# Attention scores from high and low parts of keys and queries, reciprocals spread by DMA, and another order at the seam

### What does this kernel compute?

```python
x = x + attention(layernorm(x), ctx)        # below
x = x + moe(layernorm(x))                   # 8 experts, FF 256, top 2, gelu

lat, ctx = layer_norm(latents), layer_norm(context)
q = heads(lat @ Wq);  k, v = heads(split(ctx @ Wkv))
k = concat([k1 * cos - k2 * sin, k2 * cos + k1 * sin])   # rope, on the keys alone
attn = softmax(clip(q @ k.T * DHEAD ** -0.5, -11, 11))
out = (attn @ v) @ Wo + bo
```

### Which lines change?

- Keys and queries of units 1 to 15 are stored as a rounded high part (ScalarE) and the rest (VectorE), both read as fp32r; a score is three products, high with high, high with low, low with high. Unit 0 keeps float32 scores.
- Rope's two sums go back into PSUM, and the parts are made from there.
- The reciprocals of batches 0 to 2 are stored to DRAM and read back, spread over the rows, by DMA; the last batch still uses TensorE.
- The weights' buffer has three half units in place of four, the attention's output ten tiles in place of eight; other buffers move.
- The routing is cut in three pieces (batches 0 and 1, 2, 3) in place of two; in the last unit the sums take both half sums, without the addition of rounds. Steps at the seam change places, and at the start the first context comes in two loads and the first latents and context are split straight out of PSUM.

```diff
-SPREAD_AT = (4, 5)
-PROJECT_AT = 6
-ROUTE_AT = (10, 11, 16)
+SPREAD_AT = (3, 5)
+PROJECT_AT = 7
+THIRD_AT = (5, 8)
+ROUTE_AT = (9, 10, 16)
-ROUTES = ((0, TT // 2), (TT // 2, TT))
+ROUTES = ((0, 2 * QT), (2 * QT, 3 * QT), (3 * QT, TT))
...
+            def spread_reciprocals(b):                                  # SyncE
+                heads = recips[b].rearrange("(g j) q -> j g q", j=GH)
+                sp.wait_ge(recip_done, b + 1)
+                for j in range(GH):
+                    sp.dma_start(heads[j], recip[32 * j:32 * j + G, :]).then_inc(recip_stored, 16)
+                sp.wait_ge(recip_stored, (b + 1) * GH * 16)
+                after(sp, y_done, b)
+                pairs = recips[b].rearrange("(p o) q -> o p q", o=2)
+                for odd in range(2):
+                    sp.dma_start(o_scaled[DH * odd:DH * odd + DH, :, :],
+                                 pairs[odd].partition_broadcast(DH)).then_inc(recip_spread, 16)
...
                 for kt in range(2 * r, 2 * r + 2):                      # TensorE, scores
-                    for half in range(2):
+                    terms = [(k_first[:, half, :], q_whole[:, half, :]) for half in range(2)]
+                    if n:
+                        terms = [(kp[:, n % 2, half, :].bitcast(F32R), qp[:, n % 2, half, :].bitcast(F32R))
+                                 for half in range(2) for kp, qp in ((k_hi, q_hi), (k_hi, q_lo), (k_lo, q_hi))]
+                    for i, (kp, qp) in enumerate(terms):
                         for h in range(GH):
                             rows = slice(32 * h, 32 * h + 32)
                             ins = mm(bank(h)[:, (kt % 2) * NQ:(kt % 2 + 1) * NQ],
-                                     k_rot[rows, n % 2, half, kt * P:(kt + 1) * P], q_sb[rows, n % 2, half, :],
-                                     start=(half == 0), stop=(half == 1))
+                                     kp[rows, kt * P:(kt + 1) * P], qp[rows, :],
+                                     start=(i == 0), stop=(i == len(terms) - 1))
...
             def slot(n):                                                # TensorE
                 if n:
                     weigh(n - 1)
-                if s == 1 and b:
-                    spread(b - 1, 0)
+                scores(n, 1)
                 if s == 3 and b:
                     project(b - 1)
-                scores(n, 1)
+                if s == 0 and b:
+                    sums(n - 2)
+                    sums(n - 1)
...
+            def keys_hi(n):                                             # ScalarE
+                after(act, scores_done, 2 * n - 2)
+                for half in range(2):
+                    act.wait_ge(k_turned, 2 * (n - 1) + half + 1)
+                    copy(k_hi[:, n % 2, half, :].bitcast(F32R), ps[KEY_P][:, half, :]).then_inc(k_hi_done, 1)
...
             def rotate_sum(n):                                          # VectorE
-                after(dve, scores_done, 2 * n - 2)
                 dve.wait_ge(k_sin, n)
                 dve.wait_ge(k_cos, n)
-                at, cos = k_rot[:, n % 2, :, :], ps[KEY_P]
-                v.tensor_tensor(at[:, 0, :], cos[:, 0, :], rope_s[:, 1, :], ALU.subtract).then_inc(k_turned, 1)
-                v.tensor_tensor(at[:, 1, :], cos[:, 1, :], rope_s[:, 0, :], ALU.add).then_inc(rope_done, 1)
+                at = ps[KEY_P]
+                v.tensor_tensor(at[:, 0, :], at[:, 0, :], rope_s[:, 1, :], ALU.subtract).then_inc(k_turned, 1)
+                v.tensor_tensor(at[:, 1, :], at[:, 1, :], rope_s[:, 0, :], ALU.add).then_inc(k_turned, 1)
+
+            def keys_lo(n):
+                after(dve, scores_done, 2 * n - 2)
+                for half in range(2):
+                    dve.wait_ge(k_hi_done, 2 * (n - 1) + half + 1)
+                    ins = v.tensor_tensor(k_lo[:, n % 2, half, :].bitcast(F32R), ps[KEY_P][:, half, :],
+                                          k_hi[:, n % 2, half, :], ALU.subtract)
+                ins.then_inc(rope_done, 1)
+
+            def queries_lo(n, at=QUERY_B):
+                dve.wait_ge(q_hi_done, n)
+                v.tensor_tensor(flat(q_lo[:, n % 2, :, :]).bitcast(F32R), bank(at), flat(q_hi[:, n % 2, :, :]),
+                                ALU.subtract).then_inc(q_done, 1)
...
             def slot(n):                                                # VectorE
                 if more:
+                    if n:
+                        queries_lo(n + 1)
                     rotate_sin(n + 1)
                     rotate_cos(n + 1)
-                if s == 1 and b:
+                    rotate_sum(n + 1)
+                    keys_lo(n + 1)
...
+                if s == 2 and b:
                     scale(b - 1, 0)
-                if more:
-                    rotate_sum(n + 1)
+                    scale(b - 1, 1)
```

More of the change, by code:

```diff
@@ L135 @@
 CLEAR_UNIT = 12
-SEL_UNIT = 15
+O_GROUPS = 5
 BIAS_UNIT = 4
@@ L163, in build @@
         x_parts = sb("x_parts", [P, 2, 2, NQ], F32R)
-        o_sb = sb("o_sb", [P, PAIRS, NQ])
+        o_sb = sb("o_sb", [P, 2 * O_GROUPS, NQ])
+        recips = nc.dram_tensor("recips", [B - 1, HEADS, NQ], F32, kind="Internal").ap()
         o_scaled = sb("o_scaled", [P, PAIRS, NQ])
@@ L292, in build @@
         k_turned = sem("k_turned")
+        k_hi_done = sem("k_hi_done")
+        q_hi_done = sem("q_hi_done")
+        q_first = sem("q_first")
+        in_head = sem("in_head")
         rope_done = sem("rope_done")
@@ L504, in sums, with spread @@
                     after(pe, resid_done, b)
[L505 to L508, removed]
+                if n < UNITS - 1:
+                    pe.wait_ge(ksum_done, n + 1)
+                    parts = [key_sum[:, n % 3, :, :]]
+                else:
+                    pe.wait_ge(half_done, 2 * UNITS)
+                    parts = [half_sum[:, r, :, :] for r in range(2)]
+                for i, part in enumerate(parts):
+                    for j in range(GH):
+                        ins = mm(bank(SUM_B)[32 * j:32 * j + 32, 0:NQ], sel_sum[:, g, :], part[:, j, :],
+                                 start=(g == 0), stop=(g == G - 1 and i == len(parts) - 1))
                 ins.then_inc(sums_done, 1)
-            def spread(b, k, banks=SPREAD_B):
+            def spread(k):
                 if k == 0:
                     pe.wait_ge(sel_done, 1)
-                    pe.wait_ge(recip_done, b + 1)
-                again = [j for j in range(k) if banks[j] == banks[k]]
+                    pe.wait_ge(recip_done, B)
+                    pe.wait_ge(logits_taken, 2)
+                    pe.wait_ge(hT_lo_done, 2)
+                again = [j for j in range(k) if SPREAD_LAST_B[j] == SPREAD_LAST_B[k]]
                 if again:
-                    pe.wait_ge(scaled_done, b * 4 + again[-1] + 1)
+                    pe.wait_ge(scaled_done, (B - 1) * 4 + again[-1] + 1)
                 for pair in (2 * k, 2 * k + 1):
-                    dst = bank(banks[k])[:, (pair % 2) * NQ:(pair % 2) * NQ + NQ]
+                    dst = bank(SPREAD_LAST_B[k])[:, (pair % 2) * NQ:(pair % 2) * NQ + NQ]
                     ins = mm(dst, sel_head[:, pair, :], recip_parts[:], start=True, stop=True)
@@ L594, in slot @@
                     route(0, 2)
-                if s in (1, 2) and b:
-                    spread(b - 1, s)
                 if n == 0:
-                    pe.wait_ge(q_done, 2)
+                    pe.wait_ge(q_done, 1)
                     queries(2)
@@ L628, in _ @@
             pe.wait_ge(in_first, 32)
[L629 to L632, removed]
+            for t in range(KT):
+                pe.wait_ge(norm0_done, t + 1)
+                turn(bank(0)[:, t * P:], [c_rows[:, t, :]])
+                ins = turn(bank(2)[:, t * P:], [c_rows[:, t, :]])
+            ins.then_inc(turned0, 1)
+            pe.wait_ge(norm0_done, KT + QT)
+            turn(bank(1), [x_rows[:, t, :] for t in range(QT)])
+            turn(bank(3), [x_rows[:, t, :] for t in range(QT)]).then_inc(turned0, 1)
             keep_warm(WARM[1], 7)
@@ L700, in _ @@
             weigh(UNITS - 1)
+            route(1, 0)
+            sums(UNITS - 2)
+            sums(UNITS - 1)
             pe.wait_ge(b2_done, 1)
@@ L707, in _ @@
                     up(n)
-                if n == PROJECT_AT + 1:
-                    project(B - 1)
                 if n == ROUTE_AT[2]:
-                    route(1, 2)
+                    route(2, 2)
+                if n == SPREAD_AT[1]:
+                    for i in (0, 1, 2):
+                        spread(i)
                 if n >= LAG:
                     down(n - LAG)
-                if n == 2:
-                    sums(UNITS - 2)
-                    sums(UNITS - 1)
                 if n == FT + 1:
                     spread_weights(E)
-                if n in SPREAD_AT:
-                    for k in (0, 1, 2) if n == SPREAD_AT[0] else (3,):
-                        spread(B - 1, k, SPREAD_LAST_B)
+                if n == SPREAD_AT[1]:
+                    spread(3)
```

(100 more changed lines are left out.)

179 lines of the change are left out of this document (107 added, 72 removed).

### What does the profiler show before the change?

How to read it: one execution, slowest core, us unless ns; L and a number is a source line. 1 busy time by engine, 2 the same in 40 slices (tenths; PEclk the granted TensorE clock), 3 DMA queues, 4 the chain that set the end, 5 groups by cost and what they waited for, 6 DMA issues and landing times.

```text
span 286.6 us, 6326 instructions
## 1 busy us (share of the span) xinstructions
PE 274.0 (96%) x2517; PEld 210.5 (73%) x2517; DVE 204.8 (71%) x362; ACT 163.9 (57%) x246; POOL 199.4 (70%) x153
## 2 busy tenths in 40 slices
PE   6798899999999999999999999999999999969994
PEld 6686677677777878676777877776886598858882
DVE  5899774968679493956996664899767577865543
ACT  1756976546566843554565156545526472867872
POOL 2357989879759574896596847729675874867882
PEclk9999999999999999999999999999999999999998
DMA  6990000000000000420000000000000000000101
GB/s 201 340 303 0 2 2 1 2 0 2 2 1 2 0 2 0 150 75 0 3 2 0 2 0 2 2 0 2 0 3 0 2 1 0 3 0 1 39 0 37
DMA packets 7613, 8.52 MB, mean 30 GB/s; under 512 B 912, under 2 KB 6432, under 8 KB 7328
## 3 DMA queue, kind: packets, MB, share of 16 engines
q1 hardware_dynamic: 7584, 8.12, 9.0%
HBM read 7.59 MB, written 0.52 MB: 28 GB/s over the span
## 4 chain that ended last, share of the span: by engine, by line
PE 49%; POOL 25%; issue 13%; DVE 5%; ACT 4%; DMA 1%; POOLq 1%; DVEq 0%; ACTq 0%
PE ps L474 14%; PE ps L493 13%; POOL w_split L1359 11%; POOL half_sum L1280 8%; PE ps L393 6%; PE ps L395 5%; PE ps L394 5%; POOL key_sum L1288 5%; PE ps L528 3%; PE ps L507 2%; POOL rstd L1270 2%; PE ps L399 1%; PE ps L521 1%; ACT e_buf L776 1%; DMA cT_all<-ctx_in 1%
## 5 line engine op out<-in xcount | busy, mean ns | idle before, releaser
L1280 POOL TENSOR_TENSOR half_sum<-e_buf 128x512 f32<-128x512 f32 x64 | 89.1, 1414 | 51.3 <-DVE e_buf L1002 51.1
L776 ACT ACTIVATE e_buf<-ps 128x1024 f32<-128x1024 f32 x64 | 63.8, 1027 | 64.2 <-PE ps L474 64.2
L1002 DVE TENSOR_SCALAR e_buf<-e_buf 128x1024 f32<-128x1024 f32 x64 | 60.7, 972 | 30.0 <-ACT e_buf L776 30.0
L474 PE MATMUL ps<-q_sb,k_rot 32*128 32x256 f32 x1024 | 64.5, 387 | 0.8 <-DVE k_rot L1201 0.8
L493 PE MATMUL ps<-e_buf,v_sb 128*64 128x256 f32 x512 | 58.8, 382 | 0.1
L474 PEld LDWEIGHTS ps<-q_sb,k_rot 32*128 32x128 f32 x1024 | 49.3, 184 | 12.7 <-issue 7.6
L493 PEld LDWEIGHTS ps<-e_buf,v_sb 128*64 128x64 f32 x512 | 35.8, 137 | 21.3 <-issue 5.5
L1359 POOL TENSOR_TENSOR w_split<-e_buf,w_split 128x512 fp32r<-128x512 f32 x31 | 39.7, 1293 | 11.5 <-ACT w_split L903 11.2
L1288 POOL TENSOR_TENSOR key_sum<-half_sum 128x512 f32<-128x512 f32 x32 | 44.5, 1411 | 1.3
L1214 DVE TENSOR_TENSOR e_buf<-e_buf,ps 128x512 f32<-128x512 f32 x32 | 21.5, 685 | 18.0 <-ACT e_buf L897 11.6
L897 ACT ACTIVATE e_buf<-ps,b_sb 128x512 f32<-128x512 f32 x32 | 21.9, 688 | 8.2 <-PE ps L395 8.2
(11 more groups left out here) (136 smaller groups left out, 475.8 us busy)
## 6 DMA issues: line engine op xcount, KB each, us to landing
w_ffn_raw<-w_t SPq DMA_DIRECT2D x2, 1024.0 KB, 5.2
cT_all<-ctx_in SPq DMA_DIRECT2D x1, 768.0 KB, 8.5
e_buf<-wk SPq DMA_DIRECT2D x1, 512.0 KB, 4.4
e_buf<-wq SPq DMA_DIRECT2D x1, 512.0 KB, 5.2
e_buf<-wv SPq DMA_DIRECT2D x1, 512.0 KB, 6.6
o_sb<-consts SPq DMA_DIRECT2D x1, 512.0 KB
wo_sb<-wo SPq DMA_DIRECT2D x1, 512.0 KB
cT_all<-consts SPq DMA_DIRECT2D x1, 512.0 KB, 3.5
```

The costliest lines, as they stand in the source:

```text
L474: ins = mm(bank(h)[:, (kt % 2) * NQ:(kt % 2 + 1) * NQ], k_rot[rows, n % 2, half, kt * P:(kt + 1) * P], q_sb[rows, n % 2, half, :], start=( ...
L776: nc.scalar.activation(e_at(n, r)[:, 2 * i:2 * i + 2, :, :].rearrange("p h k q -> p (h k q)"), flat(ps[i][:, :, :]), ACT.Exp, scale=SCALE) ...
L1002: v.tensor_scalar(e, e, E_MIN, E_MAX, ALU.max, ALU.min).then_inc(clip_done, 1)
L1280: ins = nc.gpsimd.tensor_tensor(half_sum[:, r, heads, :], e[:, heads, 0, :], e[:, heads, 1, :], ALU.add)
```

### What were the times without the change?

| what | value |
|---|---|
| median of 3 runs | 288.61 us (288.44 to 290.36) |
| profiled execution's own time | 288.38 us |
| its span | 286.6 us |
| TensorE (PE) busy | 274.0 us, 96% |
| VectorE (DVE) busy | 204.8 us, 71% |
| GpSimd (POOL) busy | 199.4 us, 70% |
| ScalarE (ACT) busy | 163.9 us, 57% |
| granted TensorE clock, mean | 0.997 |

### What did the forecast say?

The prediction took TensorE to bound the kernel in the attention stage. From 288.6 us it took 9 (half of TensorE's 18 us gain) and 3 (the seam), giving about 276 us, range 263 to 293.

### Did it help?

Change in run time: +5.3%.

| | before | after |
|---|---|---|
| median | 289.32 us (4 runs, 288.44 to 290.36) | 304.75 us (4 runs, 302.10 to 306.32) |
| ratio | | 1.0526, 95% interval 1.0483 to 1.0568 |
| profiled execution's own time, span | 288.38 us, 286.6 us | 305.16 us, 303.4 us |

A forecast was written before the change was run, and what follows sets the result against it.

The forecast's parts named there:

- TensorE bounds the units: Attention stage, 136 to 188 us: TensorE is busy 51.99 of 52 us, VectorE has 38.88 us of work.
- Three products on four groups of 32 rows still go out four at a time every 0.12 us: Scores of a half unit: 48 new products are 12 steps of 0.12 us, 1.44 us.
- The slower way that I named: Scores: at 61 ns per pass 48 products take 2.9 us, adding 29 us, ending near 306 us; slower: 0.18.
- 0.50 us saved per half unit: Scores on TensorE: 1.94 us falls to 1.44 us in each of 30 half units, saving 15 us.
- the 3 us of the 24 spreads: Reciprocals: 24 spreads leave TensorE for DMA at 0.12 us each, saving 3 us more.
- VectorE's addition of 2.0 us a unit: Three subtractions of 512 elements per unit at 0.68 us; VectorE goes from 38.9 to about 47.5 us per 52 us window.
- Two full engines will not both run without gaps, so I count half of TensorE's gain: Attention units: a longer chain ties TensorE and VectorE, so of TensorE's 18 us only 9 us count.
- The seam should return 3 us: Last 57 us, TensorE busy 50.51: routing the third batch earlier and dropping one addition of sums returns some 3 us.

### Why was the prediction wrong?

The forecast was 276 us with a range of 263 to 293; the kernel took 304.75 us against 289.32.

The main cause: the parts of keys and queries put about 2 us per unit on VectorE, and new steps into ScalarE's and VectorE's queues ahead of steps that TensorE needs, and TensorE, which had been busy 196.2 of 197.4 us in the units, now waits for both (188.1 of 202.9 us): it has 8.1 us less work there and 13.6 us more idle time. At the start it loses another 6.9 us the same way, and the new order of the seam costs some 3 us. Shown by runs: with VectorE's subtractions cut from 512 to 8 elements from unit 3 on the changed kernel took 298.1 us (6.6 less); with subtractions of as many elements added to the kernel before, and nothing else, that one took 296.8 us (8.0 more); with three orders mended (the first values copied ahead of the keys' rounding, the queries' bank released by a copy on ScalarE, the old seam) the changed kernel took 298.5 us (6.3 less); with load and orders mended 291.0 us; and with the keys' rounding also moved behind a copy that TensorE needs 287.2 us. This last kernel, which leaves out most of the low parts, lies 17.6 us under the change, more than the whole loss of 15.4 us, and within 1% of the kernel before.

Point by point:

- TensorE bounds the units: right for the kernel before, and the reason why every wait put on it costs time.
- Three products on four groups of 32 rows still go out four at a time every 0.12 us: right. The slower way that I named, 61 ns for each product and 306 us in all, lies near the measured time by luck: it is not what happened, since 48 products took 1.64 us, 34 ns each. Its sum was off as well: 306 us still held half of the 15 us that this way would not give; without them it comes to some 312 us (288.6 + 29.7 - 3 for the spreads - 3 for the seam).
- 0.50 us saved per half unit: too much. The steps into and out of the groups of 32 rows take 0.23 us, not 0.12; the saving is 0.30 us, 9 us over 30 half units in place of 15. With the 3 us of the 24 spreads that is 12; TensorE's busy time in the units fell by 8.1 only; 3.1 of the difference went to two stretches at a lower clock (5.36 and 5.11 us for 32 passes, not 3.67).
- VectorE's addition of 2.0 us a unit: right in size (the three subtractions took 29.5 us in 15 units).
- "Two full engines will not both run without gaps, so I count half of TensorE's gain": this is the step that failed. It treated lateness as a discount on a gain, so that 9 us would be left; in the units alone lateness cost the whole gain and 5.5 us more (202.9 us against 197.4). In the trace VectorE is not full (173.0 of 202.9 us in the units, 85%). What matters is when its results come: TensorE waited 4.97 us in the first slot for values queued behind a rounding of keys, and 9.8 us in four places before the weighing, each ending with the subtraction of the queries that stood behind other work of VectorE. Behind three of these five waits (4.97, 3.37 and 3.06 us) TensorE's granted clock was lower (0.52, 0.64 and 0.50 in the stretches behind them): behind the one of 3.37 us, 32 passes took 5.36 us, not 3.67.
- The seam should return 3 us: this step failed too. From the end of the last unit to the end the span is 4.4 us longer (67.5 against 63.1 us). With the old seam put back alone this stretch took 64.8 us at the same granted clock, so the new one costs some 3 us; the whole kernel took 302.7 us, 2.1 less, with an interval that overlaps the change's.

What stays open: the runs do not part VectorE's sum of work from the length of the chain between a unit's keys and its scores, since cutting and adding the subtractions changes both. In the best kernel here (287.2 us) TensorE has 185.3 us of work in 195.0 us of units, 10.9 us less than before, and is idle 9.7 us; 6.4 us of its waits are for the keys' low parts. The buffer of weights with three half units in place of four was not tried alone.

### What carries over to other kernels?

When work moves from a full engine to one with slack, look at each wait of the full engine and ask which new instruction now stands in front of what ends it, in the queue of the engine that releases it: here 2 us per unit on an engine that was 75% busy cost 6.6 us by taking it away and 8.0 us by adding it. A buffer that changes its releaser (here a PSUM bank from ScalarE's copy to VectorE's subtraction) takes over the lateness of the new engine's whole queue. Mending one such wait alone may gain nothing, as the next one takes its place: two orders mended singly gave nothing that could be measured, and five steps together (four of order, one of load) gave 17.6 us.

### What did the runs show of the hardware?

Small products on four row groups: 48 of 32 rows and 256 columns in 1.64 us, 34 ns each, where a product that uses all rows takes 0.12 us.

VectorE's subtraction of the queries took twice as long on average once its first operand came from SBUF and not from PSUM. Groups of VectorE in the changed kernel and in the one in which ScalarE copies the queries first (count, then busy us and mean ns):

```profile
L1085 DVE TENSOR_TENSOR q_lo<-ps,q_hi 128x512 fp32r<-128x512 f32 x15 | 10.2, 682 | 2.9 <-ACT q_hi L823 2.9
L1192 DVE TENSOR_TENSOR w_ffn<-w_ffn_raw,w_ffn 128x1024 fp32r<-128x1024 f32 x4 | 8.0, 2002 | 0.0
```

```profile
L1090 DVE TENSOR_TENSOR q_lo<-q_copy,q_hi 128x512 fp32r<-128x512 f32 x15 | 20.0, 1335 | 4.4 <-ACT q_hi L828 4.4
```

It is a wait and not a slower subtraction: of these 15, five took 0.68 to 0.69 us and ten 1.47 to 1.77. In two further kernels this subtraction was cut to 8 elements from unit 3 on, which shows the wait almost alone; first with one operand in PSUM, then with both in SBUF:

```profile
L1087 DVE TENSOR_TENSOR q_lo<-ps,q_hi 128x8 fp32r<-128x8 f32 x13 | 2.0, 157 | 1.1 <-ACT q_hi L823 1.1
L1079 DVE TENSOR_TENSOR q_lo<-q_copy,q_hi 128x8 fp32r<-128x8 f32 x13 | 11.4, 879 | 2.0 <-ACT q_hi L817 2.0
```

In the second of them one that started at 43.98 us took 0.94 us, with GpSimd adding since 43.61 us; one that started at 67.90 us, in a pause of GpSimd from 67.43 to 68.06 us, took 0.15 us.

The experts' low parts (`w_ffn`), with both operands in SBUF in both kernels, took 1217 ns on average in the kernel before and 2002 ns in the changed one. Who started first decided who waited. In the changed kernel three of the four started behind GpSimd's sums (one at 160.89 us, with GpSimd adding since 160.45 us) and took 2.20 to 2.31 us. The fourth, and all four of the kernel before, started 0.16 us ahead of them and took 1.21 to 1.22 us; there it was GpSimd's sum that took 2.20 us, where two of them one behind the other take 2.49 us when undisturbed:

```profile
101.91 1.22 DVE L1092 TENSOR_TENSOR w_ffn<-w_ffn_raw,w_ffn 128x1024 fp32r<-128x1024 f32 x1
102.07 2.20 POOL L1280 TENSOR_TENSOR half_sum<-e_buf 128x512 f32<-128x512 f32 x1 [4.35 <-DVE e_buf L1002]
```

The Trainium skill has this in "SBUF — State Buffer", section "Who interferes with whom": a VectorE instruction with two SBUF inputs contends with a GpSimd instruction that reads SBUF, and the later one waits. These rows agree: 157 ns for 8 elements with one operand in PSUM, 879 ns with both in SBUF.
